# Order of pair loads in each weight group, and keys and queries ahead of later rows where attention begins

### What does this kernel compute?

```python
def _attn(x, Wq, bq, Wk, bk, Wv, bv, Wo, bo):          # x (8, 256, 256), 16 heads of 128
    q = (x @ Wq + bq).reshape(b, h, t, dh)               # queries: heads x rows by a plain reshape
    k = (x @ Wk + bk).reshape(b, t, h, dh).transpose(0, 2, 3, 1)
    v = (x @ Wv + bv).reshape(b, t, h, dh).transpose(0, 2, 1, 3)
    logits = einsum('bhtd,bhds->bhts', q, k) * scale + causal_mask
    out = einsum('bhts,bhsd->bhtd', softmax(logits), v)
    return out.transpose(0, 2, 1, 3).reshape(b, t, h * dh) @ Wo + bo

x = x + 0.5 * ffn(layernorm(x), ...)    # ffn: 8 experts, top 2, capacity 640, plus a shared MLP
x = x + attn(layernorm(x), ...)
x = x + 0.5 * ffn(layernorm(x), ...)
```

### What does the change do?

In each group the copy of the second pair is issued ahead of the load of the next group's value weights. At the start of attention, VectorE takes the first key tile and the first query tile ahead of the last combine and the last `y`; ScalarE normalises chunks 2 and 3 between query tiles; the transposes and splits of chunk 3 move behind the values of step 0. The second feed-forward layer keeps its order.

```diff
-    def dve_late(dve, between):
+    def dve_late(dve, between, pairs_in_slots, after):
-            if k in PAIR_AT:
+            if k in PAIR_AT[:pairs_in_slots]:       # first layer: 6 of 7 pairs
...
         dve_hlo(dve, NCH - 1, NJ - 1)
-        combine((NT - 2, NT - 1))
-        dve.wait_ge(s_comb, 2 * NT)
-        dve_y(dve, NCH - 1)
+        def last_rows():
+            combine((NT - 2, NT - 1))
+        def last_y():
+            dve.wait_ge(s_comb, 2 * NT)
+            dve_y(dve, NCH - 1)
+        after(dve, lambda: combine((NT - 4, NT - 3)), last_rows, last_y)
...
+            next_pairs(g, range(1))
             sp.wait_ge(s_wo, 2 * HG * (g + 1))
             load_v(sp, g + 1)
-            next_pairs(g, NPAIR)
+            next_pairs(g, range(1, NPAIR))
...
     def act_main(act):
-        ln.normalise_act(nc, act, X, 2)
...
-                if isinstance(d, int) and d == 0 and r == QA - 1:
-                    ln.normalise_act(nc, act, X, 3)
+                if isinstance(d, int) and d == 0 and r in (1, QA + 1):
+                    ln.normalise_act(nc, act, X, 2 if r == 1 else 3)
...
+                if first and s == 0:                # ScalarE and VectorE, end of step 0
+                    ln.split_hi(nc, act, XT, ps, 3, LNB[3])
...
-    def dve_second(dve):                            # slot 10
-        ln.split_lo(nc, dve, XT, ps, 1, LNB[1])
-        dve_moments(dve, 2)
+                   ... 10: lambda dve: ln.split_lo(nc, dve, XT, ps, 1, LNB[1])}
...
-                if first and r == 1:
+                if first and r == 0:
+                    last_y()
+                if first and r == 3:
                     dve_moments(dve, 3)
...
+        dve_moments(dve, 2)
+        rows()
         keys(0, bank_of(0), 0)
+        last_rows()
         queries(0)
         ln.split_lo(nc, dve, XT, ps, 2, LNB[2])
-        ln.split_lo(nc, dve, XT, ps, 3, LNB[3])
...
                 if first and s == 1:                # TensorE
-                    pe.wait_ge(ln.s_lo, 2 * NCH)
+                    pe.wait_ge(ln.s_lo, 2 * 3)
+                    if first and s == 2:
+                        pe.wait_ge(ln.s_lo, 2 * NCH)
+                if first and s == 0:
+                    pe.wait_ge(before.s_y, NCH)
+                    ln.transpose(nc, pe, C, ps, 3, LNB[3])
...
         ln.transpose(nc, pe, C, ps, 2, LNB[2])
-        pe.wait_ge(before.s_y, NCH)
-        ln.transpose(nc, pe, C, ps, 3, LNB[3])
```

More of the change, by code:

```diff
@@ L1262, in sync_late, with next_pairs @@
         load_o(sp, 0)
-        def next_pairs(g, n):
-            for p in range(n):
+        def next_pairs(g, pairs):
+            for p in pairs:
                 sp.wait_ge(s_pr, value_tile(RG * g + p // NW, p % NW) + CT)
@@ L1275, in sync_late @@
                 load_k(sp, g + 1, j)
+            next_pairs(g, range(1))
             sp.wait_ge(s_wo, 2 * HG * (g + 1))
             load_v(sp, g + 1)
-            next_pairs(g, NPAIR)
+            next_pairs(g, range(1, NPAIR))
             sp.wait_ge(s_wv, 2 * (g + 2))
             load_o(sp, g + 1)
-        next_pairs(NG - 1, NPAIR - 1)
+        next_pairs(NG - 1, range(NPAIR - 1))
         sp.wait_ge(s_xv, 32 * NW * NR)
@@ L1466, in act_main @@
         ln.split_hi(nc, act, XT, ps, 2, LNB[2])
-        ln.split_hi(nc, act, XT, ps, 3, LNB[3])
         round(0, True, False)
@@ L1484, in dve_bias, with dve_main @@
         nc.vector.tensor_copy(BIAS[:].rearrange("p z h -> p (z h)"), bank(PB + 1, 3 * NH)).then_inc(s_bcol, 1)
-    def dve_second(dve):
-        ln.split_lo(nc, dve, XT, ps, 1, LNB[1])
-        dve_moments(dve, 2)
     dve_between = {3: dve_bias, 4: lambda dve: dve_moments(dve, 0), 6: lambda dve: dve_moments(dve, 1),
-                   8: lambda dve: ln.split_lo(nc, dve, XT, ps, 0, LNB[0]), 10: dve_second}
-    def dve_main(dve):
+                   8: lambda dve: ln.split_lo(nc, dve, XT, ps, 0, LNB[0]), 10: lambda dve: ln.split_lo(nc, dve, XT, ps, 1, LNB[1])}
+    def dve_main(dve, rows, last_rows, last_y):
         def weightsT(n):
@@ L1589, in round @@
                     values(d, s // HG, (0, 1))
+                if first and s == 0:
+                    ln.split_lo(nc, dve, XT, ps, 3, LNB[3])
+        dve_moments(dve, 2)
+        rows()
         keys(0, bank_of(0), 0)
+        last_rows()
         queries(0)
         ln.split_lo(nc, dve, XT, ps, 2, LNB[2])
-        ln.split_lo(nc, dve, XT, ps, 3, LNB[3])
         round(0, True, False)
@@ L1818, in _ @@
                 f1.dve_early(dve)
-                f1.dve_late(dve, at.dve_between)
-                at.dve_main(dve)
+                f1.dve_late(dve, at.dve_between, 6, at.dve_main)
             @block.tensor
@@ L1850, in _ @@
                 f2.dve_early(dve)
-                f2.dve_late(dve, {})
+                f2.dve_late(dve, {}, 7, lambda dve, rows, last_rows, last_y: (last_rows(), last_y()))
             @block.tensor
```

### What did one profiled run look like?

How to read it: one execution, slowest core, us unless ns; L and a number is a source line. 1 busy time by engine, 2 the same in 40 slices (tenths; PEclk the granted TensorE clock), 3 DMA queues, 4 the chain that set the end, 5 groups by cost and what they waited for, 6 DMA issues and landing times. The chain is left out here.

```text
span 1062.8 us, 21782 instructions
## 1 busy us (share of the span) xinstructions
PE 978.3 (92%) x6609; PEld 892.3 (84%) x6609; DVE 696.2 (66%) x1975; ACT 598.0 (56%) x1485; POOL 389.6 (37%) x417
## 2 busy tenths in 40 slices
PE   5997999988999999999999999999999599699996
PEld 4887998877898998899898889989999478699885
DVE  7854554777577676676776676766776686455455
ACT  4244664456566657557757657657676342466521
POOL 4673653754411232111413102413121157322275
PEclk9998999989999999999999999999999799899998
DMA  9427663240111110201111100111010312366434
GB/s 304 140 100 240 179 182 105 81 129 1 60 41 41 40 42 0 99 1 39 40 41 60 39 8 33 59 41 40 0 40 2 101 37 95 98 180 185 123 90 149
DMA packets 84493, 87.28 MB, mean 82 GB/s; under 512 B 15632, under 2 KB 70080, under 8 KB 84416
## 3 DMA queue, kind: packets, MB, share of 16 engines
q1 hardware_dynamic: 67776, 59.17, 18.1%
q0 software_dynamic: 6144, 16.79, 4.9%
q10 hardware_dynamic: 10496, 10.49, 2.8%
HBM read 43.43 MB, written 26.21 MB: 66 GB/s over the span
## 5 line engine op out<-in xcount | busy, mean ns | idle before, releaser
L1328 POOL TENSOR_SCALAR at_weights<-at_weights,at_rsum 128x128 f32<-128x128 f32 (+1 forms) x128 | 96.3, 764 | 433.6 <-DVE at_rsum L1518 433.6
L1396 ACT ACTIVATE at_weights<-at_weights,at_neg_max 128x128 f32<-128x128 f32 (+1 forms) x256 | 113.9, 450 | 3.5 <-DVE at_neg_max L1511 2.7
L1522 DVE SCALAR_TENSOR_TENSOR at_headT_lo<-ps,at_bias,at_headT_hi 128x512 fp32r<-128x512 f32 x64 | 48.1, 751 | 85.4 <-ACT at_headT_hi L1434 85.4
L434 ACT ACTIVATE f_silu<-ps 128x512 f32<-128x512 f32 (+1 forms) x48 | 28.6, 596 | 109.0 <-PE ps L82 109.0
L603 POOL DMA_INDIRECT f_gathered<-expert_out,f_gather_ix_all x64 | 71.0, 1109 | 36.8 <-issue 19.1
L80 PE MATMUL ps<-xT_hi,at_wq_hi 128*128 (+1 forms) x256 | 73.6, 288 | 6.9 <-DVE at_k L1522 6.9
L1391 ACT ACTIVATE at_weightsT_hi<-ps 128x384 fp32r<-128x384 f32 x128 | 55.8, 490 | 41.4 <-PE ps L1699 41.2
L98 DVE TENSOR_TENSOR at_v_lo<-ps,at_v_hi 128x512 fp32r<-128x512 f32 x64 | 44.3, 692 | 47.9 <-ACT at_v_hi L1439 47.9
L80 PE MATMUL ps<-at_wo_hi,at_headT_hi 128*128 128x256 f32 x256 | 73.3, 286 | 2.2 <-DVE at_headT_lo L1522 2.2
L572 POOL DMA_INDIRECT expert_in<-f_xn,f_scatter_ix x64 | 66.6, 1040 | 21.5 <-issue 18.7
L863 DVE TENSOR_TENSOR f_prod<-f_silu,ps 128x320 f32<-128x320 f32 x64 | 31.3, 489 | 65.7 <-PE ps L82 40.3
(11 more groups left out here) (200 smaller groups left out, 3525.0 us busy)
## 6 DMA issues: line engine op xcount, KB each, us to landing
f_ex_rows<-expert_in SPq DMA_DIRECT2D x16, 640.0 KB, 4.4
expert_out<-f_ex_out ACTq DMA_DIRECT2D x16, 640.0 KB, 4.7
at_xT_pair_hi<-xT_hi SPq DMA_DIRECT2D x16, 512.0 KB, 3.2
at_xT_pair_lo<-xT_lo SPq DMA_DIRECT2D x16, 512.0 KB, 3.9
expert_in<-zeros SPq DMA_DIRECT2D x2, 2560.0 KB, 16.0
f_raw_wu<-in_L_ffn_w_up_gate SPq DMA_DIRECT2D x32, 128.0 KB, 3.2
f_raw_up<-n_L_ffn_shared_w_up_gate SPq DMA_DIRECT2D x8, 320.0 KB, 4.2
x<-in_L_attn_x SPq DMA_DIRECT2D x4, 512.0 KB, 5.7
```

The source lines that it names most:

```text
L1328: nc.gpsimd.tensor_scalar(PR[:, u, 0, cols], PR[:, u, 0, cols], RS[:, u, 0, t:t + 1], None, ALU.mult).then_inc(s_norm[0], 1)
L1396: nc.scalar.activation(PR[:, u, b, cols], PR[:, u, b, cols], ACT.Exp, bias=NM[:, u, b, t:t + 1], scale=-1.0, accum_out=SUM[:, b, t:t + 1]) ...
L1522: nc.vector.scalar_tensor_tensor(out=lo, in0=bank(b), scalar=bias, in1=hi.bitcast(F32), op0=ALU.add, op1=ALU.subtract).then_inc(s_pr_lo, 1)
```

### How fast was the old version?

| what | value |
|---|---|
| median of 3 runs | 1062.8 us |
| time of the profiled execution | 1064.56 us |
| its span | 1062.8 us |
| mean granted TensorE clock | 0.969 of 2.4 GHz |
| TensorE busy | 978.3 us (92%) |
| VectorE busy | 696.2 us (66%) |
| ScalarE busy | 598.0 us (56%) |
| GpSimd busy | 389.6 us (37%) |
| granted clock at 222 to 232 us and 232 to 242 us | 0.83 and 0.83 |
| granted clock at 242 to 252 us and 252 to 262 us | 1.00 and 1.00 |
| granted clock at 283 to 286 us and 286 to 289 us | 0.75 and 0.68 |
| granted clock at 583 to 586 us and 586 to 589 us | 0.82 and 0.61 |
| granted clock at 712 to 718 us | 1.00 |
| TensorE idle at 282 to 284 us, ended by "issue" | 2.1 us |

### What did the forecast say?

The prediction took TensorE to bound the kernel in attention, with time only in its few waits and the slower clock behind them. 1062.8 - 10.2 (queue) - 4.4 (start) = 1048.2 us, range 1043.5 to 1052.5 us.

### What happened to the run time?

The kernel now needs 1.4% less time.

| | before | after |
|---|---|---|
| median of 4 runs | 1062.87 us | 1048.03 us |
| lowest and highest run | 1062.39 to 1063.23 us | 1045.34 to 1051.15 us |
| ratio, 95% interval | | 0.9862 [0.983, 0.9893] |
| profiled execution, its time and its span | 1064.56, 1062.8 us | 1051.15, 1049.4 us |
| mean granted TensorE clock of the profiled execution | 0.969 | 0.973 |

The kernel became 14.8 us faster. The four runs after lie 5.8 us apart, and the faster ones have the higher mean granted clock (0.982 and 0.980 at 1045.34 and 1046.41 us, 0.974 and 0.973 at 1049.64 and 1051.15 us).

The account below looks back on a forecast made before the run.

Parts of the forecast that it names:

- The price of a group: In attention's first three groups, the late second-pair copy's wait and slower clock cost 3.4 us a group, 10.2 us for three.
- the wait would not return elsewhere: In attention, the 10.2 us counts as gained; only the slower case, about 1066 us, moves the copy's wait to another transfer.
- Why the copy was late: In the queue, the copy stands behind value weights whose load waits for the output weights' split, buffer free some 15 us earlier.
- The start of attention: Ahead of and around step 0, half of TensorE's 8.8 us of waits is taken as gained, 4.4 us.
- The waits as separate terms: At attention's start, waits of 2.1 us (hidden tile), 4.3 us (key tiles) and 2.4 us (last query tile) sum to 8.8 us.
- Chunk 3: Ahead of step 0, one split of 1.2 us leaves the path; chunk 3's transposes (1 us) enter a step where TensorE was full.
- The feared stall of query tiles: Before step 0, query tiles stall on VectorE's combine and y; step 0 some 6 us later; about 1066 us, slower chance 0.02.
- The sum: Whole kernel: 1062.8 us less 10.2 us for the queue and 4.4 us for the start of attention gives 1048.2 us.

### Why was the prediction right in its time, and where its steps missed?

The main cause of the 14.8 us is the place of the second pair's copy in SyncE's DMA queue. With this alone changed the kernel took 1052.88 us, 9.5 us less. Before, the copy stood behind the load of the next group's value weights, its second half landed 5.9 us after its issue, and TensorE waited about 2.1 us for it in each of three groups and then ran at a mean granted clock of 0.72 over 6 us. Now it is issued 17 us ahead of that load and no wait for it is left.

**The price of a group.** The prediction compared the groups that had the wait with the last group, which had none: 76.77 - 73.40 = 3.4 us, 10.2 us for three. The traces gave 3.8, 3.6 and 3.1 us, 10.6 us together, the kernel with this part alone 9.5 us. Right to within 1 us. The wait and the clock make up this price: with the last hidden tile freed alone, the first group kept a wait of 1.95 us but the clock behind it stayed at 1.00, and the stretch from the first pair's last value tile to the copy behind pair 1 took 30.6 us, against 32.3 us before (wait and slower clock) and 28.5 us in the changed kernel (neither). That the wait would not return elsewhere held as well: the other waits of attention stayed within 0.6 us.

**Why the copy was late.** The prediction named two things at once: the copy stands behind the value weights' load, and that load waits for the output weights, though the copy's buffer is free some 15 us earlier (17 to 18 us by the two traces). The order in the queue was enough. A kernel in which the copy still stood behind that wait, and only ahead of the value weights' load, took 1054.06 us: 8.3 of the 9.5 us. There the copy was issued 0.6 us earlier and landed 4.3 instead of 5.9 us after its issue, 2.2 us sooner in all, which is the length of the wait. The other 1.2 us are not clear of noise; waits of 0.8 and 0.5 us for the copy were left in that kernel. Whether load and copy, both issued earlier in the old order, would have done as well was not run. The Trainium skill, "DMA: Bandwidth & Descriptors", section "Queues, rings and completion order", says that each DMA engine consumes the descriptors of a ring in their order; the traces agree, with 5.9 us to landing behind the load and 4.3 us ahead of it.

**The start of attention.** The prediction took half of 8.8 us of waits, 4.4 us, and gave no working for the half. With the start alone changed the kernel took 1057.58 us, 4.8 us less, and the trace of the whole change shows 3.9 us. That the size came out is luck in part: the waits fell by 2.8 us only (8.8 to 6.0 us). What gave the rest is open. The clock may have done part of it: over 215 to 255 us it fell short of full speed by 0.10, 0.16, 0.09 and 0.00 of 10 us each before, 3.5 us, and by 0.00, 0.00, 0.02 and 0.15 after, 1.7 us. But in the kernel with the copy alone moved, which has the old start, it fell short by 1.7 us too, so one pair of traces does not show that the new order brought this.

**The waits as separate terms.** The prediction listed the hidden tile's wait, the key tiles' and the query tile's and added them. This step missed: they do not add. With the last hidden tile freed alone, TensorE waited 0.6 us for it instead of 2.1 and 5.5 us for the key tile instead of 3.0, and the kernel took 1063.49 us (before, on the same chip: 1062.69 us), no less. With the key tile freed alone it took 1060.63 us, 2.1 us less, barely clear of noise. With both, and all else of the new start but the move of chunk 3, it was 1057.42 us, 4.9 us less. VectorE worked through the combines, the `y` and the key tile in one chain; freeing its first customer without the second only lets TensorE arrive earlier at the next wait.

**Chunk 3.** The prediction counted one split of 1.2 us as gone from the path ahead of step 0. This step missed too: with the transposes and splits of chunk 3 put back ahead of step 0, and the rest of the new start kept, the kernel took 1057.42 against 1057.58 us. In the changed kernel VectorE stands idle 1.2 us ahead of step 0's maxima, waiting for TensorE, and the transposes (1.0 us) now lie where TensorE has no gap. This move brings nothing measurable.

**The feared stall of query tiles.** The prediction feared that the query tiles would stall on VectorE's combine and `y` and delay step 0 by some 6 us. A small stall came, from elsewhere: a wait of 1.6 us behind ScalarE's normalisation of chunk 2 (2.06 us), which the change had put between two query tiles, and one of 1.1 us behind VectorE's moments of chunk 3, which the prediction had named.

**The sum.** 1048.2 against 1048.03 us is closer than the terms were: the queue's was 0.7 us too high against the kernel with this part alone, the start's 0.4 us too low, and the four runs after lie 5.8 us apart.

### What carries over to other kernels?

In a queue that is issued in program order, look at what stands ahead of a transfer that TensorE waits for: a load needed much later, placed one line ahead, cost here 3.1 to 3.8 us a time, where the wait alone was 2.1 us, since the clock mostly fell behind it. A repeated stretch with the wait and one without it, in the same trace, price such a change better than the sum of the waits. Waits that hang on one engine's chain in sequence are not to be added: here the first alone gave nothing, the second alone 2.1 us and both 4.9 us. And when work is moved out of one engine's way, see in front of what it lands: the normalisation moved between query tiles became a wait of its own.

### What did the runs show of the hardware?

An operation of VectorE took five times as long while GpSimd worked beside it. In the changed kernel the last combine, four operations on `x`, met GpSimd's subtraction for the value weights:

```profile
227.48 3.81 DVE L900 SCALAR_TENSOR_TENSOR x<-f_gathered,f_combine_w,x 128x256 f32<-128x256 f32 x4
```

```profile
227.56 2.66 POOL L98 TENSOR_TENSOR at_wv_lo<-at_raw_v_o,at_wv_hi 128x1024 fp32r<-128x1024 f32 x1
```

In the kernel with only the key tile first, the same four began as GpSimd's had ended, and took less than half:

```profile
229.83 1.66 DVE L900 SCALAR_TENSOR_TENSOR x<-f_gathered,f_combine_w,x 128x256 f32<-128x256 f32 x4
```

```profile
227.42 2.38 POOL L98 TENSOR_TENSOR at_wv_lo<-at_raw_v_o,at_wv_hi 128x1024 fp32r<-128x1024 f32 x1
```

The difference, 2.15 us, is that of one operation: it began at 227.87 us, took 2.63 us and ended 0.3 us after GpSimd's, while the others took 0.47 to 0.48 us each. It is no cost of the change: in the kernel before one operation of this combine took 2.61 us beside the same subtraction. The Trainium skill, "GPSIMD Engine Reference", section "1. Specifications", says that GpSimd shares its interfaces to on-chip memory with VectorE, with contention for VectorE's instructions that read two inputs from there; this operation is one, and the traces agree. What would be gained by moving GpSimd's split was not tried.

A wait of 2 us may or may not be followed by a slower clock. Five kernels (the one before, those with only the start changed, with and without chunk 3 moved, and those with only the hidden tile or only the key tile first) have the three waits for the pair copy, 1.95 to 2.17 us each. Behind 12 of these 15 waits the mean granted clock of the next 6 us was 0.72, behind the other three it was 1.00, and two of those three waits (1.95, 2.03 and 2.03 us) were longer than some that were followed by 0.72 (1.99 and 2.01 us). What made the difference is open. Behind waits of 0.8 and 0.5 us in the same place it was 1.00 both times. At 0.72, TensorE loses 1.7 us of full speed in these 6 us (an estimate: 6 x 0.28).
